# Two attention layers and two routed expert layers on one core: the router's weights gathered with the rows, y stored weighted, gathers three groups ahead, bo added during the attention

## What was changed

The normalised rows go through the double buffer xn, and ScalarE copies them into h, which has two more columns for a token's two router weights. The weights are made after the second group of one-hots; then all rows of 130 floats are stored by four DMAs. A gather fetches a row with its weights, VectorE picks the weight of the slot, and the copy of y out of PSUM multiplies by it. GpSimd takes its indices straight from the whole lists, its program of the loop is written out, and gathers run three groups ahead. Row numbers of y are first choices, then second choices; y is loaded by ten DMAs, and VectorE adds both parts to x, a group at a time. After the first routed layer the statistics are finished in two halves. GpSimd adds bo to x in the third slot of each attention group, and VectorE no longer does it while rotating.

```diff
+
+
+        hw = sb("hw", [P, TILES, D + TOPK])
+        h = hw[:, :, 0:D]
+        h_flat = hw[:].rearrange("p t d -> p (t d)")
...
+        second_i = sb("second_i", [P, ST], I32)
+        yrow_i = sb("yrow_i", [P, ST], I32)
+        chosen = sb("chosen", [P, ST, TOPK])
+        both = sb("both", [P, 4, SGT, TOPK])
+        sw = sb("sw", [P, 4, SGT])
+
+        XW = D + TOPK
+        results = sb("results", [P, 3 * 4 * SG + 4 * SGT * XW])
         quarter = [results[:, k * 4 * SG:(k + 1) * 4 * SG] for k in range(4)]
-        yb = results[:].rearrange("p (g t c) -> p g t c", t=GT, c=TOPK * D)
-        xg = quarter[0].rearrange("p (k j d) -> p k j d", j=SGT, d=D)
+        yb = results[:, 0:TOPK * TILES * D].rearrange("p (k g t d) -> p k g t d", k=TOPK, g=GROUPS, d=D)
+        xg = results[:, 3 * 4 * SG:].rearrange("p (k j d) -> p k j d", j=SGT, d=XW)
         xs = sb("xs", [P, 2, SG])
...
-        xn_dram = [dram(f"xn_dram{r}", (B * N, D)) for r in range(2)]
+        xn_dram = [dram(f"xn_dram{r}", (B * N, XW)) for r in range(2)]
...
         X_CUTS = ((0, TILES // 4), (TILES // 4, TILES // 2), (TILES // 2, TILES))
+        XN_CUTS = 4
+        GATHER_AHEAD = 3
...
             def ffn(r):
                 n = r // 2
 
-                rows = xn_dram[n].rearrange("(p t) d -> p t d", p=P)
-                with sp.Fori(0, GROUPS) as g:
-                    sp.wait_ge(xn_ready[r], g + 1)
-                    sp.dma_start(rows[:, bass.ds(g * GT, GT), :], h[:, bass.ds(g * GT, GT), :]).then_inc(xn_out[r], 16)
+                sp.wait_ge(h_kept[r], GROUPS)
+                sp.wait_ge(weights_kept[r], 1)
+                rows = xn_dram[n].rearrange("(p t) d -> p (t d)", p=P)
+                for c in range(XN_CUTS):
+                    cols = slice(c * TILES // XN_CUTS * XW, (c + 1) * TILES // XN_CUTS * XW)
+                    sp.dma_start(rows[:, cols], h_flat[:, cols]).then_inc(xn_out[r], 16)
...
                 turn(SGROUPS // 4 - 1, r == 1)
 
-                yr = y_dram[n].rearrange("(p t k) d -> p t (k d)", p=P, k=TOPK)
+                yr = y_dram[n].rearrange("(k p t) d -> k p (t d)", k=TOPK, p=P)
                 for c, (g0, g1) in enumerate(YB_CUTS):
-                    sp.dma_start(yb[:, g0:g1].rearrange("p g t c -> p (g t) c"), yr[:, GT * g0:GT * g1, :])\
-                        .then_inc(yb_in[c], 16)
-                for c, (g0, g1) in enumerate(YB_CUTS):
-                    sp.wait_ge(yb_in[c], 16 * (n + 1))
-                    sp.sem_inc(yb_ready[r], g1 - g0)
+                    for k in range(TOPK):
+                        sp.dma_start(yb[:, k, g0:g1].rearrange("p g t d -> p (g t d)"),
+                                     yr[k, :, g0 * GT * D:g1 * GT * D]).then_inc(yb_in[c], 16)
...
             def ffn(r):
                 n = r // 2
 
-                def gather(k):
+                def gather(G):
+                    k = G % 4
+                    if G >= 4:
+                        pool.wait_ge(w_chosen[r], G - 3)
+                        pool.wait_ge(xs_ready[r], G - 3)
                     for j in range(SGT):
+                        s = G * SGT + j
                         pool.indirect_dma_start(xg[:, k, j, :], None, xn_dram[n],
-                                                bass.IndirectOffsetOnAxis(ap=tcol[:, k, j:j + 1], axis=0))\
+                                                bass.IndirectOffsetOnAxis(ap=token_i[:, s:s + 1], axis=0))\
                             .then_inc(g_in[r][k], 16)
 
-                def scatter(k):
+                def scatter(G):
+                    k = G % 4
+                    pool.wait_ge(ys_ready[r], G + 1)
                     for j in range(SGT):
-                        pool.indirect_dma_start(y_dram[n], bass.IndirectOffsetOnAxis(ap=ecol[:, k, j:j + 1], axis=0),
+                        s = G * SGT + j
+                        pool.indirect_dma_start(y_dram[n], bass.IndirectOffsetOnAxis(ap=yrow_i[:, s:s + 1], axis=0),
                                                 ys[:, k, j, :], None).then_inc(y_out[r][k], 16)
...
 
-                pool.wait_ge(xn_out[r], 16 * GROUPS)
-                for k in range(2):
-                    pool.wait_ge(columns_ready[r], k + 1)
-                    gather(k)
...
-                with pool.Fori(0, GROUPS // 2) as i:
-                    for u in range(2):
-                        g = i * 2 + u
-                        xs_g = x[:, bass.ds(g * GT, GT), :]
-                        hold(share_ready[r], g + 1)
-                        pool.tensor_tensor(xs_g, xs_g, upd[:, u], ALU.add).then_inc(share_added[r], 1)
+                pool.wait_ge(xn_out[r], 16 * XN_CUTS)
+                pool.wait_ge(index_made[r], 1)
+                for G in range(GATHER_AHEAD):
+                    gather(G)
+                pool.wait_ge(yrow_made[r], 1)
+                for G in range(SGROUPS):
+                    if G + GATHER_AHEAD < SGROUPS:
+                        gather(G + GATHER_AHEAD)
+                    scatter(G)
+
...
                     if s % GT == 0:
                         values(g, s // GT)
 
+                    if s == 2:
+                        x_g = x[:, bass.ds(g * GT, GT), :]
+                        pool.tensor_tensor(x_g, x_g, bo[:].unsqueeze(1).broadcast_to([P, GT, D]), ALU.add)\
+                            .then_inc(bo_added, 1)
...
             def copy_xn(r, g, u):
 
+                if r != 2:
+                    hold(xn_ready[r], g + 1)
+                    act.activation(h[:, bass.ds(g * GT, GT), :], xn[:, u], ACT.Copy).then_inc(h_kept[r], 1)
                 act.wait_ge(xnT_read[r], g + 1)
                 act.wait_ge(xT_ready[r], g + 3)
...
                         fill(G)
 
-                act.sem_inc(share_added[r], 2)
-                with act.Fori(0, GROUPS // 2) as i:
-                    for u in range(2):
-                        g = i * 2 + u
-                        hold(share_added[r], g + 1)
-                        hold(yb_ready[r], g + 1)
-                        for j in range(GT):
-                            ins = act.activation(upd[:, u, j, :], flat(yb[:, tile(g), j, 0:D]), ACT.Copy,
-                                                 scale=wts[:, 0, tile(g * GT + j)])
-                        ins.then_inc(share_ready[r], 1)
             ffn(1)
 
...
             def normalise_project(g, u):
                 if have(g, 0):
                     normalise(g, u)
+                if isinstance(g, int) and g == GROUPS // 2 - 1:
+
+                    act.wait_ge(a_dve, 7)
...
 
                 def body(g, u):
                     if have(g, 0):
+                        if later(g):
+
+                            dve.wait_ge(xT_ready[r], g + 1)
+                            if r != 2:
+                                dve.wait_ge(h_kept[r], g - 1)
                         for j in range(GT):
                             t = g * GT + j
-                            ins = dve.tensor_scalar(flat(h[:, tile(t), :]), flat(x[:, tile(t), :]), mean[:, tile(t)],
+                            ins = dve.tensor_scalar(xn[:, u, j, :], flat(x[:, tile(t), :]), mean[:, tile(t)],
                                                     rstd[:, tile(t)], ALU.subtract, ALU.mult)
...
+                for g in range(2):
+                    one_hots(g, g)
+
+                dve.wait_ge(we_ready[r], 1)
+                ch.did(dve.tensor_scalar(den[:], wexp[:], 1.0, None, ALU.add))
+                ch.settle()
+                ch.did(dve.reciprocal(hw[:, :, D], den[:]))
+                ch.settle()
+                dve.tensor_tensor(hw[:, :, D + 1], wexp[:], hw[:, :, D], ALU.mult).then_inc(weights_kept[r], 1)
+                with dve.Fori(1, GROUPS // 2) as i:
                     for u in range(2):
-                        g = i * 2 + u
-
-                        def place(part, n):
...
                 dve.tensor_scalar(token_i[:], entry_i[:], 1, None, ALU.logical_shift_right)\
                     .then_inc(index_made[r], 1)
 
-                def columns(G, k):
-
-
-                    hold(ys_free[r], G + 1)
-                    dve.tensor_copy(tcol[:, k], token_i[:, bass.ds(G * SGT, SGT)])
-                    dve.tensor_copy(ecol[:, k], entry_i[:, bass.ds(G * SGT, SGT)]).then_inc(columns_ready[r], 1)
-
                 dve.wait_ge(index_made[r], 1)
-                for k in range(2):
-                    columns(k, k)
-
-                dve.wait_ge(we_ready[r], 1)
-                ch.did(dve.tensor_scalar(den[:], wts[:, 1], 1.0, None, ALU.add))
-                ch.settle()
-                ch.did(dve.reciprocal(wts[:, 0], den[:]))
-                ch.settle()
-                ch.did(dve.tensor_tensor(wts[:, 1], wts[:, 1], wts[:, 0], ALU.mult))
-
+                ch.did(dve.tensor_scalar(choice_i[:], entry_i[:], 1, None, ALU.bitwise_and))
+                ch.settle()
+                ch.did(dve.tensor_scalar(second_i[:], choice_i[:], 12, None, ALU.logical_shift_left))
+                ch.settle()
```

(145 more changed lines are left out.)

16 lines of the change are left out of this document (4 added, 12 removed).

## What the kernel has to compute

```python
x = x + _L0_attn_a_ref(_layernorm(x), Wl, Wr, att_l, att_r, Wf, ln_gamma, ln_beta)
x = x + _L0_ffn_ref(_layernorm(x), router_w, w1, w2)
x = x + _L0_attn_b_ref(_layernorm(x), Wq, Wk, Wv, Wo, bo)      # ... out @ Wo.T + bo
x = x + _L0_ffn_ref(_layernorm(x), router_w, w1, w2)

def _L0_ffn_ref(x, router_w, w1, w2):                # 8 experts, top 2 of them for each token
    xf = x.reshape(-1, d)
    topv, topi = jax.lax.top_k(xf @ router_w.T, k)
    topw = jax.nn.softmax(topv, axis=-1)
    idx_flat, w_flat = topi.reshape(-1), topw.reshape(-1)
    sort_idx = jnp.argsort(idx_flat)
    rev = jnp.repeat(jnp.arange(n), k)[sort_idx]     # token of each sorted slot
    sw = w_flat[sort_idx]                            # its weight
    chunks = xf[rev].reshape(e, n * k // e, d)
    h = jax.nn.gelu(jnp.einsum('ecd,edf->ecf', chunks, w1), approximate=False)
    y = jnp.einsum('ecf,efd->ecd', h, w2).reshape(n * k, d) * sw[:, None]
    return jnp.zeros((n, d)).at[rev].add(y)
```

## Where the time went without the edit

| what | value |
|---|---|
| time, median of 3 (lowest, highest) | 892.77 us (891.98, 892.83) |
| profiled execution, its time | 889.5 us |
| its span | 887.7 us |
| busy TensorE / VectorE / ScalarE / GpSimd | 70% / 55% / 52% / 57% |
| GpSimd gathers (L561) | 128, mean 958 ns |
| GpSimd scatters (L567) | 128, mean 978 ns |
| GpSimd masking in the attention (L637) | 128, mean 1276 ns, 163.3 us |
| TensorE held by that masking (L1441, idle before it) | 0.6 us, of it 0.2 us for L637 |

### Its profile

The page is one execution under the profiler, slowest core; times in us unless marked ns, Lnnn a source line. Parts: engine busy times, 40 slices in busy tenths (PEclk is TensorE's granted clock), DMA queues, the critical chain, the costliest instruction groups (busy, mean ns, idle before and its releaser), DMA issues.

```text
span 887.7 us, 18593 instructions
## 1 busy us (share of the span) xinstructions
PE 622.1 (70%) x5346; PEld 437.5 (49%) x5346; DVE 487.9 (55%) x1444; ACT 462.3 (52%) x1122; POOL 510.2 (57%) x532
## 2 busy tenths in 40 slices
PE   3820675877778504967999999999767677777650
PEld 1220543555555402535777777777554355554440
DVE  5569761111111065997999999999776111111106
ACT  1315232654455343859989899999423243333314
POOL 0140005777777540887877788778400577777744
PEclk9975856999999955997999999999885699999985
DMA  5000401222222250353322232231020122222217
GB/s 194 0 1 0 142 1 37 71 75 77 74 74 76 66 210 0 107 178 130 102 92 86 84 88 81 80 83 33 0 96 0 36 75 76 75 74 77 75 61 258
DMA packets 50354, 69.76 MB, mean 79 GB/s; under 512 B 7824, under 2 KB 37776, under 8 KB 49424
## 3 DMA queue, kind: packets, MB, share of 16 engines
q1 hardware_dynamic: 41456, 51.31, 17.9%
q0 software_dynamic: 8192, 16.79, 6.1%
q10 hardware_dynamic: 672, 1.25, 0.4%
HBM read 48.34 MB, written 20.97 MB: 78 GB/s over the span
## 4 chain that ended last, share of the span: by engine, by line
POOL 27%; PE 25%; issue 17%; DVE 14%; DMA 11%; SPq 2%; ACT 2%; POOLq 1%; DVEq 1%; ACTq 0%
POOL sb_results L637 14%; PE bank L1371 10%; DMA sb_results<-xn_dram,sb_tcol 6%; POOL sb_results L561 6%; PE bank L1341 3%; POOL y_dram L567 3%; PE ps_s L1350 2%; DVE sb_x L1136 2%; DVE sb_results L1113 2%; PE ps_s L1363 2%; DMA qk_dram<-sb_results 1%; SPq L485 1%; DMA sb_results<-y_dram 1%; DVE sb_stat L834 1%; PE ps_s L1318 1%
## 5 line engine op out<-in xcount | busy, mean ns | idle before, releaser
L561 POOL DMA_INDIRECT sb_results<-xn_dram,sb_tcol x128 | 122.6, 958 | 174.7 <-DVE sb_ecol L1092 136.9
L637 POOL TENSOR_TENSOR sb_results<-sb_results,sb_pack_third 128x512 f32<-128x512 f32 x128 | 163.3, 1276 | 41.7 <-ACT sb_results L793 41.0
L567 POOL DMA_INDIRECT y_dram<-sb_results,sb_ecol x128 | 125.2, 978 | 57.6 <-issue 37.2
L799 ACT ACTIVATE sb_results<-ps_s,sb_nm 128x128 f32<-128x128 f32 x512 | 147.9, 386 | 13.2 <-DVE sb_nm L1190 10.9
L722 ACT ACTIVATE sb_results<-ps_s 128x512 f32<-128x512 f32 x96 | 57.3, 597 | 180.5 <-PE ps_s L1363 180.5
L1371 PE MATMUL bank<-sb_w2b,sb_results 128*128 128x128 f32 x1024 | 122.0, 278 | 0.0
L1371 PEld LDWEIGHTS bank<-sb_w2b,sb_results 128*128 128x128 f32 x1024 | 119.3, 195 | 1.4 <-issue 1.0
L1108 DVE COPY sb_xs<-ps_s 128x512 f32<-128x512 f32 x32 | 22.1, 692 | 175.9 <-PE ps_s L1350 175.9
L1186 DVE COPY_PREDICATED ps_s<-sb_causal,ps_s 128x256 f32<-128x256 int32 x256 | 97.0, 424 | 11.4 <-PE ps_s L1413 10.0
L1190 DVE TENSOR_REDUCE sb_nm<-ps_s 128x2 f32<-128x256 f32 x256 | 95.9, 417 | 0.0
L1363 PE MATMUL ps_s<-sb_xs,sb_w1b 128*128 128x512 f32 x192 | 93.0, 622 | 1.6 <-DVE sb_xs L1108 1.6
(11 more groups left out here) (157 smaller groups left out, 1002.8 us busy)
## 6 DMA issues: line engine op xcount, KB each, us to landing
sb_h<-qk_dram SPq DMA_DIRECT2D x32, 288.0 KB
sb_kb<-qk_dram SPq DMA_DIRECT2D x288, 32.0 KB
sb_results<-y_dram SPq DMA_DIRECT2D x6, 1024.0 KB, 9.4
qk_dram<-sb_results SPq DMA_DIRECT2D x8, 768.0 KB, 5.3
xn_dram<-sb_h SPq DMA_DIRECT2D x16, 256.0 KB, 2.0
sb_w1b<-in_w SPq DMA_DIRECT2D x16, 256.0 KB, 2.7
sb_w2b<-in_w SPq DMA_DIRECT2D x16, 256.0 KB, 3.3
sb_results<-xn_dram,sb_tcol POOLq DMA_INDIRECT x128, 2.5
```

Source lines behind the costliest of these rows:

```text
L561: pool.indirect_dma_start(xg[:, k, j, :], None, xn_dram[n], bass.IndirectOffsetOnAxis(ap=tcol[:, k, j:j + 1], axis=0))\
L567: pool.indirect_dma_start(y_dram[n], bass.IndirectOffsetOnAxis(ap=ecol[:, k, j:j + 1], axis=0), ys[:, k, j, :], None).then_inc(y_out[r][k] ...
L637: pool.tensor_tensor(pTc[:, s % LANES].rearrange("p (k q) -> p k q", q=P), pT[:, s % LANES].rearrange("p (k q) -> p k q", q=P), C["causal_ ...
L799: ins = act.activation(pb[:, s0 % LANES, k, :], ps_s[s0 % 2][:, 2 * k * P:(2 * k + 1) * P], ACT.Exp, bias=nm[:, s0 % 2, k:k + 1])
```

## Forecast, written ahead of the run

The prediction took GpSimd's gathers and scatters, 128 x 1.27 = 163 us a loop, as the limit of both expert loops. Its terms, 15 + 8 + 5 + 6 - 6 = 28 us saved, gave 865 us, between 853 and 880.

## Timing with the edit

Faster: a run takes 3.3% less time than it did.

The changed kernel took 863.51 us (median of 4 executions, 862.49 to 866.09), against 892.4 us before beside it: ratio 0.967, 95% interval 0.965 to 0.969, faster by 29 us. Its profiled execution took 862.77 us, that of the kernel before 889.5.

A forecast was written before the change was run, and what follows sets the result against it.

The forecast's parts named there:

- Its largest term: Both expert loops: a fourth group of gathers fills GpSimd's holes and the index copies go, about 7.5 us a loop, 15 us.
- The row that the prediction gives for TensorE's wait: Expert loops: profile row cited for GpSimd's gathers and scatters being the limit, 1.25 to 1.30 us apart, while TensorE waits.
- From the last scatter of the first loop to the first rotation: After the first loop: y added by VectorE alone and statistics by halves, first rotation near 340 instead of 348.01, 8 us.
- finishing the statistics in two halves lets the rotation start early, at no cost: After the first loop: statistics finished by halves, so the first rotation can start near 340; part of the 8 us.
- the shorter way: After the first loop: the three-hop path through ScalarE and GpSimd goes, VectorE alone adds y; part of the 8 us.
- The rotations: Rotation groups: the bo add, 1.64 us beside GpSimd, leaves each; of about 10 us, 5 counted.
- the overlap: Rotation groups: TensorE and GpSimd are close behind VectorE, so only 5 of about 10 us are counted.
- The end: End of the kernel: 15.25 us of contended scaling becomes 16 adds of 0.69 us, and a hop goes, 6 us.
- cheaper adds shorten the rest: End of the kernel: 16 adds of 0.69 us replace 15.25 us of contended scaling; part of the 6 us.
- The costs: Given back: 3 us for GpSimd's extra operation in attention, 3 us for ScalarE's copy and tied buffers in three norms.
- GpSimd's extra add of bo in the attention: Each attention group: one more product-sized GpSimd operation, 1.28 us, mostly in slack, costing 3 us.
- ScalarE's copy of h and the tied buffers: Three norms: ScalarE's extra copy of h, with buffers that now tie the engines together, costing 3 us.

## Review

### Why the prediction came out right, and which of its terms did not

The prediction was 865 us, by a sum of 28 us; measured were 863.5 us, 29 us less than before. Its largest term is confirmed; the others were wrong in size, one of them in sign, and that they cancel is luck.

- **The main cause: GpSimd issues the indirect DMAs of the expert loops back to back, and the third group of gathers ahead fills the holes in that row.** Forecast: 128 issues of 1.27 us, 163 us, are the floor of a loop, and about 7.5 us of holes above it go, 15 us for both loops. Measured: the loops went from 172.2 and 171.7 us to 165.4 and 163.4, 15.1 us. With two groups ahead in the changed kernel the loops took 171.6 and 171.7 us again, the first loop's holes of 5.5, 1.8 and 2.5 us were back, and the whole took 879.1 us, 15.6 more. So the order of the gathers is over half of the 29 us, and at two groups ahead the index copies that are gone and the written-out program gave the loops nothing; whether three groups ahead need them was not tried. The row that the prediction gives for TensorE's wait shows GpSimd's alone, but the trace has it: TensorE's waits for gathered rows in the loops fell from 79.3 to 16.7 us, but 36.6 us of waits for weights came in their place: GpSimd's pace sets the loop, and TensorE only changes what it waits for.
- **From the last scatter of the first loop to the first rotation: 8 us forecast, 4.4 found** (40.0 to 35.6). The step that failed is that finishing the statistics in two halves lets the rotation start early, at no cost. ScalarE starts with the first half at 322.4, but VectorE, which rotates, is at work on the second half until 331.88, and TensorE's first projection waits until 331.89 for a count that VectorE gives behind it. The halves shorten the wait from the last statistics to the first rotation from 6.0 to 2.1 us, but VectorE runs the chain of short operations, 3.5 us, twice. With the statistics in one piece the stretch took 35.9 us. What remains is the shorter way: ScalarE and GpSimd no longer stand between y and x, and VectorE's first add comes 8.6 us after the last scatter (7.1 with one piece) instead of 10.6. That its adds no longer run beside GpSimd's gave little: from the first add to the last statistics it took 23.4 us before, 22.8 in one piece and 24.9 in halves, with waits for pieces of y among them. The shorter way itself was not tried alone, and a second execution of these stages as before took 42.6 us.
- **The rotations: 5 us forecast, 1.7 found** (60.1 to 58.4). VectorE's busy time there fell from 51.9 to 42.0 us, and nearly nothing followed. The step that failed is the overlap: the prediction named TensorE and GpSimd as the engines close behind VectorE; the limit was SyncE's queue, which issues the loads of q and k and the last stores for 26 us from the first load on, whatever VectorE does. With bo back on VectorE the stage took 60.7 us and SyncE's part still 26.0; only the stretch ahead of it grew, from 29.7 to 32.2 us.
- **The end: 6 us forecast, 3.3 found** (26.6 to 23.3). The hop that is gone gave 3.7 us: VectorE's first add comes 4.8 us after the last scatter instead of 8.5. The step that failed is that cheaper adds shorten the rest. The 16 adds cost VectorE 10.1 us instead of 15.25, near the forecast of 11, but they now wait 5.1 us for y behind the first add, and from first to last they take 15.3 us as before. With five loads of y instead of ten the stretch took 22.2 us, and the DMA engines were then busy for 90% or more of the time from 843 to 858 us, so little is left there but the transfers of y and of the output; how far they alone would let it fall stays open.
- **The costs: 6 us forecast, none found on balance.** GpSimd's extra add of bo in the attention was to cost 3 us: the stretch with the attention took 250.0 to 251.4 us with it, 250.4 without it in the changed kernel, 249.9 in the kernel before. ScalarE's copy of h and the tied buffers were to cost 3 us in the norms; instead the first gather came 2.9 us earlier (1.4 to 2.9 in the changed kernel's executions). About 1 us of it is ScalarE's table: before, its first work waited for TensorE's transposes and the load of 1.28 us stood behind them; the new copy waits for VectorE only. The kernel before with that table loaded early took 0.25% less (interval 0.05% to 0.45%). Another 0.5 us is the index copies: from VectorE's copy of the sorted entries to the first gather it is 2.1 us before and 1.7 after. The rest of the 2.9 us was not settled.

Put together, the forecast gains of 34 us were 24.4, and the forecast costs of 6 us were gains of 2.3: 26.7 us between the two profiled executions, 29 us between the medians. A sum that is right to 2 us was made of terms of which one in five was right.

The Trainium skill, "DMA: Bandwidth & Descriptors", section "Anatomy of one DMA — SWDGE (gpsimd) path", gives a DMA issued from GpSimd a nearly fixed cost of some 2 us that is mostly its completion. The trace agrees in size: the last scatter of the first loop landed 2.24 us after its start, of which GpSimd was busy for 0.97. The loop runs at the pace of the 1.27 us between issues, and the landing shows only where something waits for one scatter, as the load of the last expert's weights does.

### What to carry to other kernels

Where one engine issues without a pause, reading further ahead can win only the pauses that are left, so count them in its timeline before the change, and look for what the extra reads push back: with four groups ahead the kernel was 13 us slower than with three, since the weights of the last expert were loaded only after a scatter that now stood behind more gathers. Freeing a busy engine gives what the next limit allows, and that limit can be a queue that issues DMAs and shows no busy time at all. Splitting work into halves pays little if the engine that finishes the second half is the one that the next stage needs: here the wait shrank by 3.9 us, and the second round of short operations cost about as much.

### What the runs showed of the hardware that was not expected

- ScalarE's first table load can sit on the path. In the kernel before and in the one after (ScalarE's timeline):

```profile
17.68 1.28 ACT L660 ACT_TABLE_LOAD   x1 [16.27 <-PE ps_s L1253]
18.97 1.09 ACT L660 ACTIVATE sb_xnT<-ps_s 128x512 f32<-128x512 f32 x2
```

```profile
15.80 1.28 ACT L662 ACT_TABLE_LOAD   x1 [14.41 <-DVE sb_xn L887]
17.09 0.63 ACT L662 ACTIVATE sb_hw<-sb_xn 128x512 f32<-128x512 f32 x1
17.68 0.60 ACT L665 ACTIVATE sb_xnT<-ps_s 128x512 f32<-128x512 f32 x1
```

  One more operation on ScalarE, and its first transposed tile starts 1.29 us earlier. The Trainium skill, "ScalarE: Activation LUTs", section "What ACT_TABLE_LOAD costs", has about 1283 ns for the load; the trace agrees with 1.28 us.
- A row of 520 bytes costs GpSimd no more to gather than one of 512: 960 ns against 958.
